# A two-layer perceiver kernel: tail sums six per tile, the end of the first cross-attention overlapped with the gated attention, a new order for the rotary attention, and the row gathers alone on GpSimd's queue

**Profiler page.** The page is one execution under the profiler, slowest core; times in us unless marked ns, Lnnn a source line. Parts: engine busy times, 40 slices in busy tenths (PEclk is TensorE's granted clock), DMA queues, the critical chain, the costliest instruction groups (busy, mean ns, idle before and its releaser), DMA issues. The chain is left out here.

```text
span 2372.3 us, 48554 instructions
## 1 busy us (share of the span) xinstructions
PE 2191.2 (92%) x19151; PEld 1646.7 (69%) x19151; DVE 1103.1 (46%) x3114; ACT 343.1 (14%) x799; POOL 247.1 (10%) x303
## 2 busy tenths in 40 slices
PE   6999999999759999999996999999999999788798
PEld 5887778888548888888874676676676666455443
DVE  3666334544534444444434455454454453556523
ACT  0000011111101111111111222122222221111010
POOL 0000000000014333433330000000000000000102
PEclk8999999999869999999998999999999999989799
DMA  7223620000269999999974221211212213400134
GB/s 253 69 71 104 197 85 6 9 4 5 77 224 334 334 317 329 333 331 333 329 224 144 102 85 35 102 66 53 93 37 82 84 35 125 186 19 19 43 119 150
DMA packets 83182, 329.17 MB, mean 139 GB/s; under 512 B 10928, under 2 KB 11568, under 8 KB 73745
## 3 DMA queue, kind: packets, MB, share of 16 engines
q1 hardware_dynamic: 63216, 277.80, 32.6%
q0 software_dynamic: 18720, 47.96, 7.6%
q10 hardware_dynamic: 1152, 2.10, 0.2%
HBM read 278.04 MB, written 51.18 MB: 139 GB/s over the span
## 5 line engine op out<-in xcount | busy, mean ns | idle before, releaser
L596 PEld LDWEIGHTS psum<-work,arena 128*128 128x128 f32 x3072 | 355.2, 193 | 31.7 <-issue 30.8
L596 PE MATMUL psum<-work,arena 128*128 128x128 f32 x3072 | 355.8, 276 | 1.4 <-ACT work L1633 1.4
L385 PEld LDWEIGHTS psum<-work,arena 128*128 128x128 f32 x2560 | 295.5, 196 | 8.8 <-issue 7.6
L385 PE MATMUL psum<-work,arena 128*128 128x128 f32 x2560 | 297.0, 279 | 3.3 <-DMA arena<-in_q 1.7
L671 PE MATMUL psum<-work,arena 128*128 128x257 f32 x1024 | 233.9, 382 | 0.8 <-DVE arena L1317 0.8
L694 PE MATMUL psum<-work 128*128 128x512 f32 x512 | 225.7, 594 | 6.0 <-ACT work L1526 5.3
L1526 ACT COPY work<-psum 128x512 f32<-128x512 f32 (+1 forms) x214 | 113.0, 553 | 815.7 <-PE psum L296 704.6
L391 PE MATMUL psum<-arena,work 128*128 128x512 f32 x448 | 210.3, 623 | 22.0 <-DVE small L966 11.4
L1767 POOL TENSOR_TENSOR small<-small 128x1 f32<-128x1 f32 x136 | 74.1, 545 | 1408.5 <-issue 924.8
L671 PEld LDWEIGHTS psum<-work,arena 128*128 128x128 f32 x1024 | 190.7, 191 | 27.9 <-issue 1.2
L604 PE MATMUL psum<-arena,work 128*128 128x512 f32 x384 | 182.1, 611 | 2.0 <-DVE work L1268 2.0
(11 more groups left out here) (219 smaller groups left out, 2208.0 us busy)
## 6 DMA issues: line engine op xcount, KB each, us to landing
arena<-in_experts SPq DMA_DIRECT2D x64, 2304.0 KB, 9.9
expert_rows<-work SPq DMA_DIRECT2D x8, 2304.0 KB, 9.1
work<-in_ctxT SPq DMA_DIRECT2D x32, 514.0 KB, 4.2
work<-in_ctx SPq DMA_DIRECT2D x32, 512.0 KB, 3.7
work<-in_ctx_tail SPq DMA_DIRECT2D x32, 450.0 KB, 3.3
arena<-in_experts SPq DMA_DIRECT2D x8, 1024.0 KB, 17.6
arena<-in_qkv SPq DMA_DIRECT2D x1, 6144.0 KB, 19.3
work<-expert_rows SPq DMA_DIRECT2D x21, 256.0 KB, 2.7
```

What stands on the lines that cost most here:

```text
L385: done = nc.tensor.matmul(to[:, n * P:(n + 1) * P], w[:, j, at:at + P], src[:, j * P:(j + 1) * P], start=(j == 0), stop=(j == KD - 1))
L596: done = nc.tensor.matmul(to[:, n * P:(n + 1) * P], w[:, at:at + P], xgT[e % 2][:, j * P:(j + 1) * P], start=(j == 0), stop=(j == KD - 1))
```

**Starting point.**

| | us |
|---|---|
| median of 3 runs | 2374.94 |
| lowest and highest run | 2372.73, 2375.61 |
| the profiled execution, device time | 2374.14 |
| its span, first to last instruction | 2372.3 |

**Computes.**

```
x = x + xattn0(layernorm(x), ctx)   # 16 heads of 64, causal mask: row s sees context rows 0..s only;
                                    # masked scores are -1e30, so a row whose own scores are masked
                                    # out takes its share of the mean over the rest of the context
x = x + attn0(layernorm(x))         # 16 heads of 64, causal, output times sigmoid(x @ w_gate.T)
x = x + moe0(layernorm(x))          # 64 experts, 8 per row, at most 128 rows an expert, silu(g) * u
x = x + xattn1(layernorm(x), ctx)   # 16 heads of 64 over all 257 context rows
x = x + attn1(layernorm(x))         # 16 heads of 32, rotary q and k, slope bias by distance
x = x + moe1(layernorm(x))          # 8 experts, 2 per row
```

**Modification.**

- **Tail sums**: `TAILS = 6`. Two tails are summed after the first softmax, then six in each of the passes 0 to 4, one, two, one and two after the four takes. SP asks for a tail as soon as the buffer is free. The first two tails are now loaded after `wo0`.
- **Rest values sooner**: the pass with `rest=True` is that of tile 5 to 6, one earlier.
- **The end of `xattn0`**: `correct(0)` and `layernorm(0)` for `attn0` stand in the last pass, ahead of `take_out`; PE does q and k of `attn0`'s tile 0 (`following`) ahead of the last `values`. `wqkv0` is loaded one tile earlier.
- **Rotary attention**: `rotary()` on PE, DVE and ScalarE replaces the shared pass. PE: q and k of i+1, values product of i, v of i+1, output of i, turned q and k of i+1, positions of i-2, rows of i-1, turned x of i+2, scores of i+1, logits of i-1. `softmax` is split into `shift_scores` and `turn_probs`; ScalarE takes out the values product.
- **GpSimd's queue**: only the memset, the drain, gathers and scatters are left, the memset and the drain first. `iota128`, `wq1`, `wk1` and `wv1` are loaded by SP, the last three behind the last expert's weights; each tile of x goes to `x_d` from ScalarE's queue, beside its normalised rows. The semaphore `s_routed` is gone.
- **Layernorm**: `inverse_root` has seven operations: one for the seed, and three rounds of two.

```diff
@@ PE, attention @@
-            with rounds(pe, TILES - 2, counts):
+            with rounds(pe, TILES - 3, counts):
                 tile()
-            tile(rest=st.cross, turn=False)
+            tile(rest=True)
+            tile()
+            queries_keys(True, following)
             values()
             project_out()
...
+            def rotary():
+                turn_xn()
+                queries_keys(True)
+                taken = c.proj.value()
+                project("v", True)
+                turned = rest_keys(taken)
+                turn_xn()
+                scores(turned)
+                pe.wait_ge(s_w[st.loads["out"]], 16)
+                for i in range(TILES - 1):
+                    queries_keys()
+                    taken = c.proj.value()
+                    values()
+                    project("v")
+                    project_out()
+                    turned = rest_keys(taken)
+                    if i >= 2:
+                        positions_in_experts(pe, c)
+                    if i == 1:
+                        pe.wait_ge(s_w["tables1"], 16 * TABLES1)
+                    if i >= 1:
+                        rows = turn_rows(pe, c, i - 1)
+                    if i + 2 < TILES:
+                        turn_xn()
+                    scores(turned)
+                    if i >= 1:
+                        choice_logits(pe, c, rows)
+                rows = turn_rows(pe, c, TILES - 2)
+                values()
+                positions_in_experts(pe, c)
+                choice_logits(pe, c, rows)
+                project_out()
+                positions_in_experts(pe, c)
@@ DVE @@
+            nc.vector.tensor_scalar(root.bitcast(I32), var.bitcast(I32), -0.5, SEED, ALU.mult, ALU.add)
+            for share in SHARES:
+                dve.drain()
+                nc.vector.scalar_tensor_tensor(step, root, var, root, ALU.mult, ALU.mult)
+                dve.drain()
+                nc.vector.scalar_tensor_tensor(root, step, 3.0 * share * share, root, ALU.subtract, ALU.mult)
...
+                def sums(takes=iter((1, 2, 1, 2))):
+                    for m in itertools.islice(to_sum, next(takes)):
+                        sum_tail(m, i * TAILS + 2 + m)
...
+                    if st.cross and isinstance(i, int) and i + 2 == TILES:
+                        dve.wait_ge(s_vrw, 16 * SEQS)
+                        correct(0)
...
+                def step_(i, places=True, rows=True, ahead=True):
+                    shift_scores()
+                    if places:
+                        take_choice_logits(dve, c)
+                    turn_probs()
+                    first()
+                    if rows:
+                        normalise_rows(dve, i - 1)
+                    if places:
+                        choose_experts(dve, c, i - 2)
+                    for half_ in range(2):
+                        add_to_x(i, half_)
+                    if ahead:
+                        layernorm_measured(dve, i + 2)
+                    if places:
+                        take_places(dve, c, i - 2)
...
-                for b in range(SEQS):
-                    sum_tail(b, 0)
                 dve.wait_ge(s_const, 16 * 2)
...
+            layernorm(dve, 1)
             softmax(0)
+            if st.cross:
+                for m in range(2):
+                    sum_tail(m, m)
...
-                tile(i)
-            tile(TILES - 3, tails=2 * SEQS)
-            tile(TILES - 2, ln=not st.cross, rest=st.cross, tails=0)
+                tile(i, tails=TAILS)
+            tile(TILES - 3, rest=True)
+            tile(TILES - 2)
             take_out()
-            if st.cross:
-                dve.wait_ge(s_vrw, 16 * SEQS)
-                correct(0)
-                layernorm(dve, 0)
@@ ACT @@
             act.dma_start(xn_d[bass.ds(i * P, P), :], xr).then_inc(s_xn_d, 16)
+            act.dma_start(x_d[bass.ds(i * P, P), :], x[:, bass.ds(i * D, D)]).then_inc(s_x_d, 16)
@@ GpSimd @@
-            pool.wait_ge(s_end["attn0"], 1)
-            pool.dma_start(iota128, t["iota128"]).then_inc(s_w["iota128"], 16)
-            pool.dma_start(x_d.rearrange("(t p) d -> p t d", p=P), x.rearrange("p (t d) -> p t d", t=TILES)).then_inc(s_x_d, 16)
-            load(wk1, "k1", HD // P, s_w["k1"])
-            load(wv1, "v1", KD, s_w["v1"])
-            pool.wait_ge(s_xn_d, 16 * TILES)
-            pool.wait_ge(s_routed, 1)
-            load(wq1, "q1", KD, s_w["q1"])
-            pool.wait_ge(s_x_d, 16)
             nc.gpsimd.memset(zero, 0.0)
             pool.drain()
+            pool.wait_ge(s_xn_d, 16 * TILES)
...
             gather(2, 0)
+            pool.wait_ge(s_x_d, 16 * TILES)
@@ SP @@
-            load_tail(0, 0)
-            load_tail(1, 0)
...
             load(wo0, "o0", H * DH // P, s_w["o0"])
+            load_tail(0, 0)
+            load_tail(1, 1)
...
+                for m in range(TAILS):
+                    sp.wait_ge(s_tail_used, i * TAILS + m + 1)
+                    load_tail(m, i * TAILS + m + 2)
...
+            load_next_head(TILES - 2, (TILES - 3) * xattn0.per_proj + 4)
             load(wqkv0, "qkv0", 3 * KD, s_w["qkv0"])
+            load_next_head(TILES - 1, (TILES - 2) * xattn0.per_proj + 5)
...
+            sp.wait_ge(s_onehot, EXPERTS)
+            load(wq1, "q1", KD, s_w["q1"])
+            load(wk1, "k1", HD // P, s_w["k1"])
+            load(wv1, "v1", KD, s_w["v1"])
```

More of the change, by code:

```diff
@@ L499, in tile @@
                 if route is not None:
-                    turned_rows = turn_rows(pe, c, route) if st.rope else turn_routed(pe, c)
+                    turned_rows = turn_routed(pe, c)
                 values()
-                if route is not None and st.gated:
+                if route is not None:
                     router_logits(pe, c, turned_rows)
@@ L505, in tile @@
                     rest_values()
-                turned = second(turned_rows=turned_rows if route is not None and st.rope else None)
+                turned = second()
                 if rest:
@@ L1075, in softmax @@
                 nc.vector.transpose(pT, s).then_inc(s_pt, 1)
+            def softmax(i, between=lambda: None, after=lambda: None):
+                shift_scores(i)
+                between()
+                turn_probs(i)
                 after()
@@ L1128, in tile @@
                     take_turned_rest()
-                if route is not None and st.rope:
-                    take_choice_logits(dve, c)
-                if route is not None and st.gated:
+                if route is not None:
                     choose_slots(dve, c)
@@ L1136, in between @@
                         take_rest_out()
-                    if route is not None and st.rope:
-                        choose_experts(dve, c, route)
                     add_to_x(i, 0)
@@ L1172, in attention_dve @@
             if st.cross:
-                counts += [(n, 16 * SEQS // 2) for n in c.tail]
+                counts += [(n, 16 * TAILS // 2) for n in c.tail]
             if st.gated:
@@ L1577, in exps, with rotary, take_out, step_ @@
                     nc.scalar.activation(restp, restp, ACT.Exp).then_inc(s_e, 1)
-            take_xn()
+            def rotary():
+                own = [a.rearrange("p b (k n) -> p b k n", n=S) for a in (
+                    psum[:, SCORE * BANK:(SCORE + SEQS) * BANK].rearrange("p (b n) -> p b n", b=SEQS)[:, :, 0:st.chunks * S],)][0]
+                def take_out():
+                    c.vals.add(st.rows)
+                    wait(act, s_o, c.vals.value())
+                    nc.scalar.copy(oT[:, 0:D].rearrange("p (k b n) -> p b k n", b=SEQS, n=S), own).then_inc(s_o_ready, 1)
+                def step_(places=True, rows=True, ahead=True):
+                    exps()
+                    if places:
+                        choice_exp()
+                    take_out()
+                    for to in (v, qT, kT):
+                        act_take(act, c, to[:, 0:D])
+                    if rows:
+                        take_rows()
+                    if ahead:
+                        take_xn()
+                c.vals.add(TILES * (xattn0.rows + attn0.rows))
+                take_xn()
+                for to in (v, qT, kT):
+                    act_take(act, c, to[:, 0:D])
+                take_xn()
+                step_(False, False)
+                step_(False)
+                with rounds(act, TILES - 4, [(c.tp, st.per_tp), (c.sm, 1), (c.route, 1), (c.vals, st.rows)]):
+                    step_()
+                step_(ahead=False)
+                exps()
+                choice_exp()
+                take_rows()
+                take_out()
+                choice_exp()
+            if st.rope:
+                rotary()
+                return
+            if not entered:
+                take_xn()
             take_first()
```

233 lines of the change are left out of this document (85 added, 148 removed).

**After the run.** The edit saved 2.5% of the run time.

The changed kernel takes 2314.31 us at the median of four runs (2307.51 to 2316.32), the kernel before 2373.84, also of four: a ratio of 0.9745 with a 95% interval of 0.9721 to 0.9768. The forecast was 2313, range 2298 to 2334. The profiled execution of after is the fastest of the four (2307.51, span 2305.7), so the spans differ by 66.6 us where the sum of the terms was 61.7 and the medians differ by 59.5.

The account below looks back on a forecast made before the run. PE, busy for 92% of the span, was taken as the bound, so only its waits counted. Terms summing to 61.7 us off the profiled 2374.14 gave 2312.4, and with 0.8 for the median 2313, range 2298 to 2334.

Parts of the forecast that it names:

- First tile: first tile: without four tail sums ahead of it the mask starts earlier, and the layernorm is shorter; 7.9 us saved.
- tile 5: first attention, pass of tile 5: with no sums left its 4.04 us stall and the clock loss go; 6.0 us saved.
- six sums: first attention: six sums in each of five passes stall PE 1.05 us a pass; 5 us lost, ends 1 and 21.
- End of the first attention: projecting the gated attention's q and k a pass earlier removes PE's waits and clock loss; 9.1 us saved.
- GpSimd's queue: ahead of the first expert: with memset and drain done early the gather leaves at once; 15.9 us saved, bounds 0 to 17.
- Loads at the experts' end: experts' end: three 2 MB loads beside the last scatters slow one hop; 3 us lost, from 0 to 8.
- Rotary attention: seven rotary passes: the new order overlaps PE and DVE at 21.0 us a pass; 24 us saved, bounds 7 to 33.
- End of the rotary attention: last rotary scores to second mixture: shorter layernorms, one now run during ScalarE's exponentials; 4.0 us saved, from 1.5 to 7.
- Layernorm: all 49 layernorms: 0.71 us shorter each, mostly hidden behind PE; 2.8 us saved by four on the path.
- the alternation of PE and DVE: rival, rotary passes: every handover is awaited, 38 us a pass, 95 us lost, 2432 us in all; chance 0.04.
- the queue's move: rival, ahead of the first expert: it saves only issue time, GpSimd's 15.52 us idle stays, 2328 us; chance 0.07.
- The stalls of the sums: rival, first attention: six sums stall PE and drop the clock in every pass, 21 us lost, 2329 us; chance 0.11.

Follow-up runs that it names:

- experiment 10: experiment 4 with the values of the rest made in the last pass, as before the change: 2323.73 us, ratio 0.9797 to the kernel before.
- experiment 6: the changed kernel with `take_out` ahead of the layernorm in the first cross-attention's passes: 2303.77 us, ratio 0.9704 to the kernel before.
- experiment 4: the changed kernel with the first attention's end not overlapped, the values of the rest still a pass sooner: 2309.81 us.
- Experiment 1: the kernel before with only GpSimd's memset and drain moved to the head of its program, loads still on GpSimd: 2369.78 us, ratio 0.9987.
- experiment 5: the changed kernel with `wk1`, `wv1` and `wq1` loaded as early as in the kernel before, but on SP's queue: 2306.92 us.
- experiment 3: the changed kernel with the rotary values product copied by VectorE instead of ScalarE: 2314.29 us, ratio 0.9749 to the kernel before.
- experiment 7: the changed kernel with the old root of eleven operations in place of seven in the layernorm: 2323.63 us.
- experiment 2: the changed kernel with the rotary attention's old order on TensorE, VectorE and ScalarE, values product copied by VectorE: 2334.87 us.
- experiment 12: the changed kernel with early loads on SP, `take_out` first, `awv1` ahead of the router's tables, and the second mixture's expert weights a rotary pass later: 2296.92 us.

**Why the prediction was right, and which steps were not.**

The total was right, and largely by the method: PE's waits were priced stage by stage, and the work under its cover was priced at nothing. Two steps had the size but not the cause, and one term was too large. That the sum came so near is in part luck: the rotary passes were 5.6 short of their term in this trace, and the first tile, the end of the first attention and the end of the rotary attention together 7.6 above theirs.

- *First tile, tile 5, six sums.* The mechanisms held. The first tile's wait fell by 8.6 (forecast 7.9); the rest of its 10.7 is a start 0.7 sooner and a first pair of q and k that took 15.86 instead of 17.14. Taking the sums out of tile 5 gave 6.4 (from the scores of tile 5 to those of tile 7, before against experiment 10; forecast 6.0); 1.3 more up to the gated attention's first scores is mostly the shorter layernorm. The six sums cost 4.2 (forecast 5), and experiment 6 shows the path: `take_out` behind the layernorm.
- *End of the first attention.* The failed step: "With the next stage's q and k projected one pass earlier all of that goes". Experiments 4 and 10 show that the values of the rest a pass sooner give 8.9 and the overlap 1.4 at most. Once `vrw` is there, DVE has corrected and normalised tile 0 before PE is through with the last output (experiment 4). The feared wait for `vrw` did not come: in the changed kernel `correct(0)` waits for no transfer.
- *GpSimd's queue.* The reading of the 15.52 us as the drain's wait fits the trace (the load of `wq1` landed 19.0 us after its issue), but the next step failed: "With the memset and drain done long before, the gather goes out at about 660.3, lands a median 6.1 later". Experiment 1 does just that and gains 3.0 us in the stage, because the gather then takes 14.7; experiment 5 shows that it is late because it stands behind the loads in GpSimd's own queue. Taking the loads off that queue, which the change also did, was what paid: 18.3 with the layernorms, against 17.3. With the DMA engines as full, the gather took 6.6 us when the loads were in SP's queue and 14.7 when they were in GpSimd's own. The Trainium skill (page "DMA: Bandwidth & Descriptors", section "Issuing engines are not separate DMA queues") says that another issuer saves only issuing time. These two runs do not agree with that.
- *Loads at the experts' end.* -2.0 in the stage against -3; experiment 5 gives 5.9 back by moving the loads, so the term is rather at the upper end of its bounds. One reading under it was wrong: the scatter at 1227.69 is the fourth from the end, not the last, which is issued at 1247.34 (row below). From the fourth-last scatter to GpSimd's end it took 24.6 us before and 27.4 after, longer by the 2.8 of one hop; from the last one 4.9 and 5.0. PE waited 17.78 ahead of the second cross-attention, not 14.34.

```profile
1247.34 1.55 POOL L1781 DMA_INDIRECT x_rows<-work,small  x1 [0.50 <-issue]
```

- *Rotary attention.* The mis-sized term: 18.4 (18.9 to 22.8 in other traces), not 24. The steady pass is 20.8, as the layout of 21.0 had it. What it left out are PE's pauses for no engine, 1.89 and 1.64 us in the first pass and 1.65 in the last, and the granted clock of 0.92 and 0.93 in the last two. Nor was DVE close to being the bound (experiment 3).
- *End of the rotary attention.* 5.8, inside 1.5 to 7, against 4.0.
- *Layernorm.* 0.92 each instead of 0.71: a round of two operations takes 0.54 from start to start, not 0.60. By experiment 7 the shorter root is worth 9.3 us in all.

Of the rivals, the alternation of PE and DVE did not appear, and the queue's move saved far more than issue time. The stalls of the sums stayed under 1.6 without a drop of the clock in this trace; in the traces of experiments 2, 3, 5 and 10 the first of the five passed the 2 us that were to be a sign of being wrong, and the clock fell behind it (in experiment 5 the output took 8.78 us instead of 7.07). In every pass, as that rival had it, it did not happen. (Its price, five times 1.85 + 2.14, is 20 and not 21.)

**What to carry to other kernels.**

Cut two traces at the same events and give each stage its own sum; a total can be right while two of its causes are wrong, as here. When a wait ends because two things were changed at once (a result sooner, and work put over the wait), run each alone: here the sooner result was 8.9 of 10.3. Keep a queue that carries short urgent gathers free of bulk loads, and keep the bulk off the last scatters. Where PE stands in the middle of a row of matmuls and no engine ends it, look at the DMA queue of the instructions before blaming a handover.

**What the runs showed of the hardware that was not expected.**

- A gather issued behind a 2 MB load in GpSimd's queue took 14.7 us to deliver, and 6.6 with the same loads in SP's queue, the DMA engines being full in both.
- PE paused for 0.9 to 7.2 us in the middle of a row of matmuls that waits for no engine, 52 times over 0.8 us in 14 traces, and each time a 16 KB packet of the DMA queue "instruction" had landed 1.2 to 1.6 us before it went on. It happened with the DMA engines full (experiment 12's third pass) and idle (the kernel before at 2082), and busy engines did not always bring it (the first pass of experiment 10, share 0.70).
- In the last two rotary passes the granted clock fell to 0.92 and 0.93, in the first of them without an idle row of over 0.3 us before it. What it answers to stays open; in experiment 4, with the same code, the last pass but one took 20.9 us.
